# Attention on one core: one run of value products per group, a halved exponential on three rotating banks, four banks for the rest

### Which function is being tuned?

```python
x1 = layernorm(x, ln1_g, ln1_b)
q = (x1 @ wq).reshape(B, S, NH, dh)
k = (x1 @ wk).reshape(B, S, NH, dh)
v = (x1 @ wv).reshape(B, S, NH, dh)
scores = jnp.einsum('bqhd,bkhd->bhqk', q, k) * dh ** (-0.5)
p = jax.nn.softmax(scores, axis=-1)
attn_out = jnp.einsum('bhqk,bkhd->bqhd', p, v).reshape(B, S, H) @ wo
x = x + attn_out
...
gate_v, gate_i = jax.lax.top_k(probs, TOP_K)   # routing of the rows to 64 experts
```

### What was edited?

Each second-pass tile gets a bank, a signal and an exponential of its own (512 wide), on banks 0, 1 and 2 in rotation; bank 3 joins the banks for everything else. Both key tiles of a group are multiplied with the values in one run of eight products, placed behind all other work of its step. The sums of an output tile are copied and turned one step earlier.

```diff
+    SCORE_BANKS = 3
...
-        PV_LAG, KEEP_LAG, TURN_LAG = 5, 8, 9
+        PV_LAG, KEEP_LAG, TURN_LAG = 5, 7, 8
...
-        SPARE = (4, 5, 7)
+        SPARE = (3, 4, 5, 7)
...
+        def score_bank(m):
+            return k.ps[m % SCORE_BANKS]
...
                     if t < LAST:
-                        act.wait_ge(scored, t + 1)
                         if t >= P_SLOTS:
                             act.wait_ge(pv_done, (t - P_SLOTS) // HG + 1)
-                        pair = k.psum[:, t % 2 * 2 * GC:(t % 2 + 1) * 2 * GC]
-                        act.activation(probs[:, t % P_SLOTS, :], pair, ACT.Exp, scale=DH ** -0.5).then_inc(exp_done, 1)
+                        for j in range(2):
+                            act.wait_ge(scored, 2 * t + j + 1)
+                            act.activation(probs[:, t % P_SLOTS, j * GC:(j + 1) * GC], score_bank(2 * t + j)[:], ACT.Exp,
+                                           scale=DH ** -0.5).then_inc(exp_done, 1)
...
-                    if t >= 2:
-                        pe.wait_ge(exp_done, t - 1)
                     for j in range(2):
                         kt = 2 * kp + j
-                        last = pe.matmul(k.ps[t % 2 * 2 + j][:], k6[0:ROWS + 3, slot, h, kt * P:(kt + 1) * P],
-                                         q6[0:ROWS + 3, slot, h, qh * GC:(qh + 1) * GC], start=True, stop=True)
-                    last.then_inc(scored, 1)
+                        if 2 * t + j >= SCORE_BANKS:
+                            pe.wait_ge(exp_done, 2 * t + j - SCORE_BANKS + 1)
+                        pe.matmul(score_bank(2 * t + j)[:], k6[0:ROWS + 3, slot, h, kt * P:(kt + 1) * P],
+                                         q6[0:ROWS + 3, slot, h, qh * GC:(qh + 1) * GC], start=True,
+                                  stop=True).then_inc(scored, 1)
...
                     uses = stream[t]
-                    for n, kind, x in uses[:1]:
+                    for n, kind, x in uses:
                         fill[kind](n, x)
-                    for j in range(2):
-                        g = group_at(t, PV_LAG + 2 * j)
-                        if g is not None:
-                            times_v(g, j)
-                    for n, kind, x in uses[1:]:
-                        fill[kind](n, x)
+                    g = group_at(t, PV_LAG)
+                    if g is not None:
+                        times_v(g, 0)
+                        times_v(g, 1)
```

More of the change, by code:

```diff
@@ L1205, in load @@
                     if u >= SLOTS:
-                        sp.wait_ge(scored, STEPS * (u - SLOTS + 1))
+                        sp.wait_ge(scored, 2 * STEPS * (u - SLOTS + 1))
                     for j, (dst, order) in enumerate(((q6, Q_TERMS), (k6, K_TERMS))):
@@ L1242, in _ @@
                 sp.dma_start(sh.b1[:], d["moe_b1"]).then_inc(sh.b1_in, 16)
-                sp.wait_ge(scored, LAST)
+                sp.wait_ge(scored, 2 * LAST)
                 sp.wait_ge(pv_done, GROUPS)
@@ L1623, in times_v @@
                     kt = 2 * kp + j
-                    pe.wait_ge(exp_done, HG * (g + 1))
+                    pe.wait_ge(exp_done, 2 * HG * (g + 1))
                     if kt == 0 and g:
@@ L1699, in _ @@
                     uses = stream[t]
-                    for n, kind, x in uses[:1]:
+                    for n, kind, x in uses:
                         fill[kind](n, x)
-                    for j in range(2):
-                        g = group_at(t, PV_LAG + 2 * j)
-                        if g is not None:
-                            times_v(g, j)
-                    for n, kind, x in uses[1:]:
-                        fill[kind](n, x)
-                pe.wait_ge(exp_done, LAST)
+                    g = group_at(t, PV_LAG)
+                    if g is not None:
+                        times_v(g, 0)
+                        times_v(g, 1)
+                pe.wait_ge(exp_done, 2 * LAST)
                 pe.wait_ge(summed_up, NG)
```

### Where does the old version spend its time?

How to read it: one execution, slowest core, us unless ns; L and a number is a source line. 1 busy time by engine, 2 the same in 40 slices (tenths; PEclk the granted TensorE clock), 3 DMA queues, 4 the chain that set the end, 5 groups by cost and what they waited for, 6 DMA issues and landing times. The chain is left out here.

```text
span 1285.6 us, 17029 instructions
## 1 busy us (share of the span) xinstructions
PE 953.5 (74%) x5335; PEld 562.8 (44%) x5335; DVE 778.9 (61%) x2234; ACT 569.8 (44%) x1005; POOL 432.7 (34%) x627
## 2 busy tenths in 40 slices
PE   2487405997488971625999999999999940999990
PEld 1263403865367771411233333333333220999990
DVE  3255874248664428815988889889888420454534
ACT  0335106023432100920466666766667730765653
POOL 6741330050252205322000145125224344455554
PEclk9999999599568886865799999999999975999995
DMA  2210003000830000194003031230300071898906
GB/s 55 53 34 1 0 3 150 1 1 1 323 153 1 1 1 14 68 170 106 2 2 50 2 59 40 32 51 16 54 2 8 11 295 27 264 328 293 295 24 200
DMA packets 64559, 102.65 MB, mean 80 GB/s; under 512 B 12415, under 2 KB 46192, under 8 KB 63434
## 3 DMA queue, kind: packets, MB, share of 16 engines
q1 hardware_dynamic: 55690, 90.83, 24.8%
q0 software_dynamic: 6656, 8.44, 2.4%
q10 hardware_dynamic: 2112, 2.10, 0.5%
HBM read 75.80 MB, written 30.80 MB: 83 GB/s over the span
## 5 line engine op out<-in xcount | busy, mean ns | idle before, releaser
L1365 DVE TENSOR_REDUCE att_maxes<-psum 128x1 f32<-128x512 f32 x512 | 326.1, 684 | 46.9 <-PE psum L1596 40.1
L1557 ACT ACTIVATE rt_arena<-psum 128x1024 f32<-128x1024 f32 x256 | 252.8, 1022 | 150.5 <-PE psum L1615 147.9
L1596 PE MATMUL psum<-rt_arena 96*128 96x512 bf16 x512 | 189.5, 406 | 20.7 <-DVE att_vv L1359 10.3
L1615 PE MATMUL psum<-rt_arena 99*128 99x512 bf16 x512 | 154.3, 384 | 1.0 <-DMA rt_arena<-max_dram 0.6
L1628 PE MATMUL psum<-rt_arena,att_vv 128*32 128x512 f32 x1024 | 137.0, 608 | 0.6 <-ACT rt_arena L1557 0.6
L1596 PEld LDWEIGHTS psum<-rt_arena 96*128 96x128 bf16 x512 | 49.9, 98 | 196.2 <-DVE att_maxes L1365 143.2
L1893 ACT ACTIVATE moe_he<-psum,rt_b 128x256 f32<-128x256 f32 x256 | 102.0, 475 | 52.0 <-PE psum L1918 51.7
L1825 POOL DMA_INDIRECT y_dram<-moe_ye,moe_dest x80 | 77.8, 973 | 86.4 <-DVE moe_ye L1873 56.8
L1918 PE MATMUL psum<-moe_xe_t,rt_arena 128*128 128x128 f32 (+1 forms) x512 | 81.5, 303 | 1.6 <-DVE moe_xe_t L1865 1.6
L1924 PE MATMUL psum<-rt_arena,moe_he 128*128 128x128 f32 x632 | 80.9, 275 | 1.0 <-ACT moe_he L1893 1.0
L1278 POOL TENSOR_SCALAR att_neg_max<-att_row_max 128x16 f32<-128x16 f32 x16 | 4.1, 257 | 223.5 <-DVE att_row_max L1372 223.5
(11 more groups left out here) (291 smaller groups left out, 1703.4 us busy)
## 6 DMA issues: line engine op xcount, KB each, us to landing
rt_arena<-in_moe_w SPq DMA_DIRECT2D x64, 576.0 KB, 5.7
rt_arena<-terms_dram SPq DMA_DIRECT2D x96, 128.0 KB, 6.3
moe_xe<-buf_dram SPq DMA_DIRECT2D x64, 130.0 KB, 5.4
buf_dram<-xa SPq DMA_DIRECT2D x4, 2048.0 KB, 15.7
terms_dram<-att_terms SPq DMA_DIRECT2D x16, 384.0 KB, 5.6
ffn_tv_w<-in_tv_w SPq DMA_DIRECT2D x2, 2048.0 KB
y_dram<-xa SPq DMA_DIRECT2D x2, 2048.0 KB, 26.0
moe_y_got<-y_dram SPq DMA_DIRECT2D x4, 512.0 KB, 8.4
```

Of the source, the lines that this page charges most:

```text
L1365: dve.reduce_max(maxes[:, w % 2, i % MAXES:i % MAXES + 1], spare_bank(n)[:], AXX).then_inc(bank_freed, 1)
L1557: act.activation(probs[:, t % P_SLOTS, :], pair, ACT.Exp, scale=DH ** -0.5).then_inc(exp_done, 1)
L1596: pe.matmul(take_bank(n)[:], q6[0:ROWS, slot, h, qt * P:(qt + 1) * P], k6[0:ROWS, slot, h, half * GC:(half + 1) * GC], start=True, stop=Tr ...
L1615: last = pe.matmul(k.ps[t % 2 * 2 + j][:], k6[0:ROWS + 3, slot, h, kt * P:(kt + 1) * P], q6[0:ROWS + 3, slot, h, qh * GC:(qh + 1) * GC], s ...
```

### How long did it take before?

| | value |
|---|---|
| time, median of 3 (lowest to highest) | 1286.02 us (1285.54 to 1289.68) |
| profiled execution: its time, its span | 1287.43 us, 1285.6 us |
| granted TensorE clock, mean of the span | 0.877 |
| busy in the span: PE, DVE, ACT, POOL | 953.5, 778.9, 569.8, 432.7 us |
| stretch 780 to 820 us, busy of 40 us: PE, DVE, ACT, POOL | 39.61, 35.61, 26.78, 11.09 us, granted clock 1.00 |
| stretch 860 to 900 us, the same | 39.10, 35.92, 27.58, 18.72 us, granted clock 1.00 |

### Faster or slower?

The kernel needs nearly the same time, 0.39% more.

The changed kernel takes 1293.4 us (median of 20 runs, 1288.1 to 1301.9); the kernel before, run beside it, takes 1289.15 us (20 runs, 1285.4 to 1292.6). The ratio is 1.0039, 95% interval 1.0025 to 1.0053: about 5 us slower. The profiled execution took 1299.5 us, 6 us above its kernel's median and 12 us above the profiled one of before, so not all that the traces differ by is the change's.

The account below looks back on a forecast made before the run. TensorE was taken to bound the attention steps. Savings of 0.24 us in 35 groups give 8 us, less 2 us for VectorE, which made 1280 us, with a range from 1267 to 1294.

Parts of the forecast that it names:

- One change fewer per group saves about 0.24 us: TensorE, attention steps: one change between value products and score tiles removed, 0.09 us in, up to 0.15 out; about 15 us over 64 groups.
- a stall for the third score bank: Smooth groups: TensorE's eighth score tile waits for the fifth exponential, 0.2 to 0.3 us, which eats the saving.
- the saving stays: Groups filled with turns, projections or routing: ScalarE catches up, so 35 groups, over half, keep 0.24 us each, 8 us.
- a bridge for VectorE: VectorE must bridge a value run of 1.9 us with four banks; 2 us subtracted from the saving.
- ScalarE's free third: ScalarE has a third of its time free, so half-width exponentials costing 0.17 us more per step were called affordable.
- The way to the other side that was named: Half exponentials take 0.59 us back to back; about 30 smooth groups stall some 0.5 us net: 1296 us; slower given 0.26.
- the 0.17 us more: ScalarE, each step's exponentials: two 512-wide ones at 594 ns against one 1,024-wide at 1022 ns.

### Why was the prediction wrong?

The change was forecast to save time: 1280 us against 1286, by merging two runs of value products into one and giving first-pass tiles a fourth bank, at the price of three score banks. It measured 1293.4 us, 0.39% (5 us) slower than the kernel before in the same series. The time lay inside the range of 1267 to 1294, but on the other side.

**The main cause** is the merged run of value products: it is longer than what the other engines have queued. It holds TensorE for 1.86 us, while ScalarE lives on at most three tiles of 0.5 us and VectorE on at most four of 0.62. With the new banks and halves, but the value products in two short runs at their old places, the kernel took 1284.2 us, ratio 0.996; with the merge it is 1.0039. The merge on the kernel before, whose VectorE has three banks, cost 2.9% (1324.79 us). The cost shows in two places. In the last 32 steps, which grew from 44.1 to 53.7 us, four steps of score tiles and value products alone take 3.93 us with four score banks and short runs, 4.92 with three banks and short runs, 4.79 with four banks and the merged run, and 5.27 with three and the merged run: the bank and the merge both cost. And in steps 32 to 224 the twelve groups in which the sums of an output tile are copied and turned take 5.9 us more than with short runs. The change also copies and turns these sums one step earlier, which wasn't tried alone.

The place behind all other work costs too, but at few points. At the last turn of the maxima TensorE waits 3.60 us for GpSimd with a ready value run behind. Two short runs behind everything gave back the whole gain of the banks (0.9997), in steps 32 to 224 by 4.7 us at the twelve turns of the maxima; in those steps the changed kernel has no value run in the step of such a turn.

Point by point:

- "One change fewer per group saves about 0.24 us": right in size for TensorE's own work. The merged run takes 1.86 us against 2.00, and one change from score tiles into value products, 0.09, is saved as well.
- In smooth groups a stall for the third score bank eats the saving: right in the main. A group took 5.71 us against 5.68, with pairs of score tiles stretched by 0.1 us each; other smooth groups took 5.55 to 5.60, so about 0.1 us was left.
- **The step that failed** is the next one: in groups filled with turns and projections "the saving stays", 35 times 0.24 us. The middle did get shorter, by about 4 us where no low-clock stretch disturbs it, but not through the merge. With short runs at their old places steps 32 to 224 took 312.2 us, with the merged run 316.5 to 318.8. What gained there was the fourth bank for first-pass tiles and turns, about 8 us (321.0 with three banks, 312.2 with four, of which 0.7 is a low-clock stretch). The prediction counted that bank only as a bridge for VectorE and took 2 us off. And in the filled groups with the copy and turn of an output tile's sums ScalarE didn't catch up: dry after the merged run and then busy with the copy, it let TensorE wait for a score bank. One such group took 6.77 us, against 6.29 before and 6.22 with short runs.
- **And it left out a stage.** It priced 64 groups as if all had first-pass tiles in them. From step 234 on none is left, and ScalarE needs as long for a group's exponentials (eight halves without a pause, 3.93 us) as TensorE for its work, so a saving on TensorE is worth nothing. Four steps went from 4.17 to 5.27 us, and the last 32 steps from 44.1 to 53.7, more than the middle gained. ScalarE's free third, the reason for calling the halves affordable, is an average over the middle that doesn't hold there.
- The way to the other side that was named, halves of 0.59 us even back to back, gave 1296 us, near the result, by a mechanism that isn't there. Eight halves take 4.03 us, 0.50 each, and halves on four banks changed nothing in the middle (321.0 us both).
- The place behind all other work was in the change and not weighed. Moving one value run, that of step 233, ahead of the last turn of the maxima took the changed kernel to 1288.16 us, ratio 0.9995 (0.9974 to 1.0016). Of the 5.7 us between the ratios, 1.7 are found in its trace; where the rest comes from stays open.

The bank arithmetic has a rule beside it. The Trainium skill, "Perfetto Trace Analysis", section "Identifying Performance Opportunities", says that the same gap repeating on the engine that should be saturated can mean that there isn't enough SBUF or PSUM for the next tile. This case's traces agree: ScalarE's gap in the tail repeats at 1.25 us with three banks and a merged run, 0.76 with four banks, 0.39 with three banks and short runs (there twice in four steps), and is gone with four banks and short runs. The same section says that the most-contended engine can change over a kernel, and that one then optimizes within each regime, besides interleaving them. The tail here is such a regime: TensorE bounds the steps before it, and ScalarE is busy without a pause there once it has four banks and short runs.

### What carries over to other kernels?

Before you lengthen a run on a shared in-order engine, compare its length with what the engines behind it have in their banks: banks times the time of one tile. Here 1.86 us stood against three times 0.5, and what was saved on TensorE was paid back with more, above all where a waiting engine had another job right after the run. Price each stage of a pipeline on its own, the end above all, where one of the streams has run out and another engine sets the pace; and put work that is ready ahead of work that waits on a long chain. When you compare two stretches of two traces, look at the granted clock of both first: a low-clock stretch was worth 0.7 us in one trace here and 1.6 in another.

### What did the runs show of the hardware?

- A 512-wide exponential is shown with 612 ns, yet eight in a row take 4.03 us and twenty take 9.93, so 0.50 us each; two 1,024-wide ones in a row took 1.94 in the kernel before. Fed without gaps, a pair of halves (0.99 us) costs about what a wide one does (0.97), not the 0.17 us more that the durations of single ones suggest.
- Two column-tiled value runs back to back flow into one another: 1.86 us for the eight products of the merged run (the trace shows two records for each), against 1.00 us twice for four. The Trainium skill, "TensorEngine Tiling (Array Packing)", section "Key Properties", says that a change of the tiling mode drains TensorE; what is saved, 0.14 us and the 0.09 us of one start behind a score tile, agrees with a drain at each change, though no trace here shows the drain itself.
- TensorE stood still for 3.60 us near the end of the first pass, and its granted clock went to the lower level (1.2 GHz) 1.8 us before the wait ended and stayed there for 6.8 us; a value run that takes 1.92 us was shown with 3.64. So 5.0 us of work ran at half speed, which by my estimate cost up to 2.5 us on top of the wait.
- The length of a single wait didn't decide whether the clock fell. At the same turn TensorE waited 2.51 us in the kernel before, and the clock stayed up; it waited 2.51 us with halves on three score banks and short runs, and the clock fell for 3.4 us; it waited 1.74 us with one value run moved ahead, and the clock fell for 6.8 us.
